# Chunk outputs turned by DMA transposes instead of matmuls, and expert products and value projections as 32-column matmuls

## The edit

- `pe_otr` is gone. The sync engine issues two DMA transposes for each chunk (outputs, then row sums) to new SBUF tiles; VectorE adds the two halves, sums four copies of the row sums, and normalises from SBUF, now in the third slot of the next chunk.
- Each matmul of the expert products and of the value projections becomes four of 32 columns.
- In `pe_slot` expert products and value projections come first, ahead of the query, key and gate work; VectorE's copy of a finished expert product comes first in its slot too.
- Constants for the old turn go, and the one statistics matmul takes its ones from `gx`.

```diff
+    def turn_out(self, sy, q):
+        S = self.S
+        sy.wait_ge(S["oev"], q + 1)
+        sy.dma_start_transpose(out=self.sb["ot"][:], in_=self.outs()
+                               ).then_inc(S["ott"], 16)
+        sy.dma_start_transpose(out=self.sb["zt"][:], in_=self.zs()
+                               ).then_inc(S["ott"], 16)
...
                 if MMS[i + 1] // 32 > MMS[i] // 32:
                     self.spill_m(sy, MMS[i] // 32)
+                if c % 8 == 0 and i >= 8:
+                    self.turn_out(sy, i // 8 - 1)
...
         for kt in range(8):
-            last = pe.matmul(self.BK["F1"][:, 0:512],
-                             xt[:, kt, th * 128:(th + 1) * 128],
-                             self.wslice(2, kt, dc * 512, 512),
-                             start=(kt == 0), stop=(kt == 7))
+            for r in range(0, 128, 32):
+                x0 = th * 128 + r
+                last = pe.matmul(self.BK["F1"][r:r + 32, 0:512],
+                                 xt[:, kt, x0:x0 + 32],
+                                 self.wslice(2, kt, dc * 512, 512),
+                                 start=(kt == 0), stop=(kt == 7))
...
-    def pe_otr(self, pe, q):
-        S = self.S
-        self.f1_acquire(pe, F1["otr", q])
-        pe.wait_ge(S["oev"], q + 1)
-        F, last = self.BK["F1"], None
-        for i in range(4):
-            pe.matmul(F[:, i * 66:i * 66 + 64],
-                      self.outs()[:, i * 128:(i + 1) * 128],
-                      self.sb["id2"][:], start=True, stop=True)
-            last = pe.matmul(F[:, i * 66 + 64:i * 66 + 66],
-                             self.zs()[:, i * 128:(i + 1) * 128],
-                             self.sb["c32"][:], start=True, stop=True)
-        last.then_inc(S["f1_full"], 1)
...
-        mm = pe.matmul(self.BK["F0"][:, 0:512], self.AR[:, a:a + 128],
-                       self.AR[:, w:w + 512], start=(kt == 0),
-                       stop=(kt == 31))
+        mm = None
+        for r in range(0, 128, 32):
+            mm = pe.matmul(self.BK["F0"][r:r + 32, 0:512],
+                           self.AR[:, a + r:a + r + 32],
+                           self.AR[:, w:w + 512], start=(kt == 0),
+                           stop=(kt == 31))
...
     def pe_slot(self, pe, b, c):
-        if c % 8 == S_OTR and 8 * b + c // 8 >= 1:
-            self.pe_otr(pe, 8 * b + c // 8 - 1)
+        for j in range(MMS[b * SLOTS + c], MMS[b * SLOTS + c + 1]):
+            self.pe_mm(pe, j)
+        if b + 1 < NB and c in S_V:
+            self.pe_v(pe, b + 1, S_V.index(c))
...
     def dve_norm(self, dv, q):
...
-        dv.wait_ge(S["f1_full"], F1["otr", q] + 1)
+        dv.wait_ge(S["ott"], 32 * (q + 1))
...
-        dv.reciprocal(rz[:, 0:4], self.BK["F1"][:, 64:64 + 3 * 66 + 1:66])
+        dv.reduce_sum(rz[:, 4:8], self.sb["zt"][:, :, 0:128:32], axis=AXX)
+        dv.tensor_tensor(of[:], ot[:, :, 0:64], ot[:, :, 64:128], ALU.add)
+        dv.drain()
+        dv.reciprocal(rz[:, 0:4], rz[:, 4:8])
...
     def dve_slot(self, dv, b, c):
...
-        if c % 8 == S_OTR and 8 * b + c // 8 >= 1:
+        i = b * SLOTS + c
+        if MMS[i + 1] // 32 > MMS[i] // 32:
+            self.dve_mev(dv, MMS[i] // 32)
+        if c % 8 == S_NORM and 8 * b + c // 8 >= 1:
             self.dve_norm(dv, 8 * b + c // 8 - 1)
```

More of the change, by code:

```diff
@@ L42 @@
 SLOTS = 64
-S_OTR = 1
+S_NORM = 2
 S_LN = 2
@@ L65, in slot_cost @@
             cost += {"qk": 4.0, "v": 8.0, "gl": 2.0}[what]
-    if c % 8 == S_OTR:
-        cost += 1.0
     if b + 1 < NB:
@@ L114, in f1_items @@
         for c in range(SLOTS):
-            if c % 8 == S_OTR and 8 * b + c // 8 >= 1:
-                at["otr", 8 * b + c // 8 - 1] = n
-                n += 1
             if b == 0:
@@ L134, in f1_items @@
                     n += 1
-    at["otr", 127] = n
-    at["stat"] = n + 1
+    at["stat"] = n
     return at
@@ L156 @@
     "wout0", "wout1", "win0", "win1", "win2", "win3",
-    "pro_full", "pro_free", "qdup", "var", "rstd", "xn", "xt", "xts0", "xts1", "st", "exp", "av", "oev",
+    "pro_full", "pro_free", "qdup", "var", "rstd", "xn", "xt", "xts0", "xts1", "st", "exp", "av", "oev", "ott",
     "f0_full", "f0_free", "f1_full", "f1_free", "mst0", "mst1",
@@ L258, in gpsimd @@
         S, sb, dram, AR = self.S, self.sb, self.dram, self.AR
-        g.memset(sb["ones"][:], 1.0)
         g.memset(sb["onesb"][:], 1.0)
-        g.memset(sb["c32"][:], 1.0 / 32)
         for par in range(2):
@@ L336, in load_m @@
             sy.wait_ge(S["av"], 2048)
-            sy.wait_ge(S["f1_free"], F1["otr", 127] + 1)
         else:
@@ L387, in sync @@
                     self.spill_m(sy, MMS[i] // 32)
+                if c % 8 == 0 and i >= 8:
+                    self.turn_out(sy, i // 8 - 1)
+        self.turn_out(sy, 127)
         self.load_m(sy, 1)
@@ L648, in pe_slot @@
                 self.pe_qk(pe, b + 1, S_QK.index(c))
[L649 to L652, removed]
     def tensor(self, pe):
@@ L689, in tensor @@
                 n = 32 * e + i
-                if n == N_OTR:
-                    self.pe_otr(pe, 127)
                 if n == N_STAT:
@@ L694, in tensor @@
                     pe.wait_ge(S["stin"], 1)
-                    pe.matmul(self.BK["F1"][:, 0:2], sb["ones"][:],
+                    pe.matmul(self.BK["F1"][:, 0:2], sb["gx"][:],
                               sb["small"][:, 2:4], start=True, stop=True
@@ L804, in dve_norm @@
     def dve_norm(self, dv, q):
-        S, rz = self.S, self.sb["rz"]
+        S, rz, ot, of = self.S, self.sb["rz"], self.sb["ot"], self.sb["of"]
         b, qc = q // 8, q % 8
-        dv.wait_ge(S["f1_full"], F1["otr", q] + 1)
+        dv.wait_ge(S["ott"], 32 * (q + 1))
         if qc == 0 and 1 <= b <= NBO:
             dv.wait_ge(S["yst"], 16 * 2 * b)
+        dv.reduce_sum(rz[:, 4:8], self.sb["zt"][:, :, 0:128:32], axis=AXX)
+        dv.tensor_tensor(of[:], ot[:, :, 0:64], ot[:, :, 64:128], ALU.add)
         dv.drain()
-        dv.reciprocal(rz[:, 0:4], self.BK["F1"][:, 64:64 + 3 * 66 + 1:66])
+        dv.reciprocal(rz[:, 0:4], rz[:, 4:8])
         dv.drain()
-        last = None
         for i in range(4):
@@ L816, in dve_norm @@
             th = i % 2
-            last = dv.scalar_tensor_tensor(
-                self.y(th)[:, c:c + 64], self.BK["F1"][:, i * 66:i * 66 + 64],
+            dv.scalar_tensor_tensor(
+                self.y(th)[:, c:c + 64], of[:, i, :],
                 rz[:, i:i + 1], self.xn(b, th)[:, c:c + 64],
                 ALU.mult, ALU.add)
-        last.then_inc(S["f1_free"], 1)
     def dve_ystat(self, dv, b):
@@ L871, in dve_gates_out @@
         dv.tensor_tensor(g3, g3, rb, ALU.mult)
+        dv.memset(gx[:], 1.0)
     def dve_slot(self, dv, b, c):
         S = self.S
-        if c % 8 == S_OTR and 8 * b + c // 8 >= 1:
+        i = b * SLOTS + c
+        if MMS[i + 1] // 32 > MMS[i] // 32:
+            self.dve_mev(dv, MMS[i] // 32)
+        if c % 8 == S_NORM and 8 * b + c // 8 >= 1:
             self.dve_norm(dv, 8 * b + c // 8 - 1)
-        if c == S_OTR + 1 and b >= 1:
+        if c == S_NORM and b >= 1:
             self.dve_ystat(dv, b - 1)
@@ L899, in dve_slot @@
                 self.dve_v(dv, b + 1, S_V.index(c))
-        i = b * SLOTS + c
-        if MMS[i + 1] // 32 > MMS[i] // 32:
-            self.dve_mev(dv, MMS[i] // 32)
         if b == 8 and c == 60:
@@ L937, in vector @@
         dv.wait_ge(S["init"], 1)
-        dv.wait_ge(S["ident"], 16)
-        dv.tensor_add(sb["id2"][:], sb["ident"][:, 0:64],
-                      sb["ident"][:, 64:128])
         self.dve_ln(dv, 0)
@@ L998, in _build @@
                 ("AR", [128, AR_N], BF16), ("wg", [128, 8 * NE], BF16),
-                ("ident", [128, 128], BF16), ("ones", [128, 128], F32),
-                ("id2", [128, 64], BF16), ("onesb", [128, 32], BF16),
-                ("c32", [128, 2], BF16),
+                ("ident", [128, 128], BF16),
+                ("onesb", [128, 32], BF16), ("ot", [128, 4, 128], BF16),
+                ("zt", [128, 4, 128], BF16), ("of", [128, 4, 64], F32),
                 ("small", [128, 16], F32), ("lst", [128, 24], F32),
-                ("mv", [128, 4], F32), ("rz", [128, 4], F32),
+                ("mv", [128, 4], F32), ("rz", [128, 8], F32),
                 ("yst", [128, 6 * 64], F32), ("lg", [128, NTO * NE], F32),
```

## The program it belongs to

```python
xn = _layernorm(x, axis=-1)                      # x: (4, 4096, 1024)
x = x + attn(xn, Wq, Wk, Wv) + ffn(xn, w_gate, w_in, w_out)

def attn(x, Wq, Wk, Wv):                         # H = 16 heads
    Q = (x @ Wq.T).reshape(H, b, s, dkh)         # K and V likewise
    scores = jnp.einsum('hbqd,hbkd->hbqk', Q, K)
    atten = jax.nn.softmax(scores, axis=-1)
    out = jnp.einsum('hbqk,hbkd->hbqd', atten, V).reshape(b, s, -1)
    y = out + x
    return (y - mu) / jnp.sqrt(var + EPS)        # mean and variance over a whole batch

def ffn(x, w_gate, w_in, w_out):                 # 8 experts, the two best of each token
    for e in range(E):                           # no function between the two products
        y = y + gates[:, e:e + 1] * ((x @ w_in[e].T) @ w_out[e].T)
```

## The kernel as it stood

| | |
|---|---|
| time, median of 3 | 3243.55 us (3242.97 to 3244.21) |
| profiled execution, its own time | 3259.18 us |
| its span | 3257.6 us |
| TensorE busy | 3197.0 us, 98% |
| ScalarE busy | 2010.2 us, 62% |
| VectorE busy | 955.5 us, 29% |
| DMA, mean rate | 93 GB/s |

### One profiled run, no edit

How to read it: one execution, slowest core, us unless ns; L and a number is a source line. 1 busy time by engine, 2 the same in 40 slices (tenths; PEclk the granted TensorE clock), 3 DMA queues, 4 the chain that set the end, 5 groups by cost and what they waited for, 6 DMA issues and landing times.

```text
span 3257.6 us, 69686 instructions; the slowest of 8 cores (3236.3 to 3257.6 us)
## 1 busy us (share of the span) xinstructions
PE 3197.0 (98%) x26498; PEld 1225.0 (38%) x26498; DVE 955.5 (29%) x2038; ACT 2010.2 (62%) x2100; POOL 179.5 (6%) x338
## 2 busy tenths in 40 slices
PE   6999999999999999999999999999999999999999
PEld 3334343433333333334343434343433333344444
DVE  3313131313132222222231313131313211355644
ACT  3667776777777777777777777777777777300000
POOL 1000100000000000000000000000000000000000
PEclk8899999999999999999999999999999999999999
DMA  9262737464554546372627273736354446422312
GB/s 171 57 113 63 125 77 117 85 106 96 89 109 79 107 77 119 60 124 57 117 53 132 54 125 64 123 67 111 79 96 81 83 87 146 109 65 65 93 43 104
DMA packets 112427, 303.90 MB, mean 93 GB/s; under 512 B 10736, under 2 KB 48624, under 8 KB 103920
## 3 DMA queue, kind: packets, MB, share of 16 engines
q0 software_dynamic: 53504, 207.69, 39.6%
q1 hardware_dynamic: 58608, 91.77, 9.0%
HBM read 465.67 MB, written 33.55 MB: 153 GB/s over the span
## 4 chain that ended last, share of the span: by engine, by line
PE 91%; issue 3%; ACT 2%; DVE 2%; DMA 1%; DVEq 0%; POOL 0%; ACTq 0%; POOLq 0%
PE P_F L573 27%; PE P_O L603 16%; PE P_S L587 16%; PE P_S L704 11%; PE P_F L528 8%; PE P_O L614 6%; PE P_F L539 4%; PE P_F L704 3%; ACT AR L430 2%; DMA AR<-wvT 1%; PE P_F L551 1%; PE P_F L499 1%; DVE yst L830 0%; DVE lst L718 0%; DVE lst L717 0%
## 5 line engine op out<-in xcount | busy, mean ns | idle before, releaser
L430 ACT ACTIVATE AR<-P_S 128x1024 bf16<-128x1024 f32 x2048 | 1981.4, 1022 | 794.2 <-PE P_S L589 791.1
L573 PE MATMUL P_F<-AR 128*128 128x512 bf16 x4096 | 1046.4, 381 | 1.3 <-DVE AR L839 0.5
L587 PE MATMUL P_S<-AR 64*128 64x512 bf16 x2048 | 636.9, 384 | 28.2 <-ACT AR L430 26.2
L589 PE MATMUL P_S<-AR 64*128 64x512 bf16 x2048 | 638.8, 385 | 0.0
L603 PE MATMUL P_O<-AR 128*32 128x512 bf16 x8192 | 635.5, 387 | 0.9 <-DVE AR L802 0.7
L573 PEld LDWEIGHTS P_F<-AR 128*128 128x128 bf16 x4096 | 346.8, 97 | 518.6 <-issue 241.9
L614 PE MATMUL P_O<-AR,onesb 128*32 128x512 bf16 x4096 | 401.8, 382 | 0.0
L704 PE MATMUL P_S<-AR 128*128 128x512 bf16 x1640 | 362.4, 379 | 1.1 <-DVE AR L839 1.1
L587 PEld LDWEIGHTS P_S<-AR 64*128 64x128 bf16 x2048 | 146.3, 93 | 479.7 <-issue 472.5
L246 POOL DMA_DIRECT2D AR<-win x256 | 138.0, 546 | 2598.4 <-PE P_F L573 2593.4
L801 DVE CAST AR<-P_O 128x512 bf16<-128x512 f32 x128 | 88.5, 692 | 653.2 <-PE P_O L614 653.2
(11 more groups left out here) (85 smaller groups left out, 1104.6 us busy)
## 6 DMA issues: line engine op xcount, KB each, us to landing
AR<-win POOLq DMA_DIRECT2D x256, 512.0 KB, 9.4
AR<-wout POOLq DMA_DIRECT2D x64, 1024.0 KB, 16.3
AR<-xb SPq DMA_DIRECT2D x48, 512.0 KB, 11.2
md<-AR SPq DMA_DIRECT2D x128, 128.0 KB, 7.8
AR<-md SPq DMA_DIRECT2D x8, 2048.0 KB, 13.8
out<-AR SPq DMA_DIRECT2D x16, 512.0 KB, 2.6
AR<-AR SPq DMA_DIRECT2D x30, 256.0 KB, 4.1
xtd<-AR SPq DMA_DIRECT2D x8, 512.0 KB, 7.6
```

The lines of the kernel that those rows point to most:

```text
L430: ac.activation(AR[:, o:o + 1024], self.pS[n % 2][:, 0:1024], AF.Exp, bias=-EXPS).then_inc(S["exp"], 1)
L573: mm = pe.matmul(self.BK["F0"][:, 0:512], self.AR[:, a:a + 128], self.AR[:, w:w + 512], start=(kt == 0), stop=(kt == 31))
L587: pe.matmul(self.pS[n % 2][:, 0:512], AR[0:64, k0:k0 + 128], AR[0:64, q0:q0 + 512], start=True, stop=True)
L589: pe.matmul(self.pS[n % 2][:, 512:1024], AR[64:128, k0:k0 + 128], AR[64:128, q0:q0 + 512], start=True, stop=True).then_inc(S["st"], 1)
```

## Expected

TensorE was taken to bound the kernel, with 91% of the chain that ends last. Matmul step 80 us plus turn 31 us made 111 us, less some 15 us for ScalarE: 3147 us, 3105 to 3270 in 8 of 10 cases.

## Measured

The kernel now needs 7.1% more time.

The changed kernel takes 3478.16 us in the median against 3243.6 us for the kernel before. The ratio of the two is 1.0705, with a 95% interval of 1.0689 to 1.0722: some 229 us slower. (Runs in which one half of the chip ran at a visibly lower clock than the other are left out of every ratio, and so of the 229 us, while 3478.16 us is the median of all five runs.) The profiled execution has a span of 3469.7 us on its slowest core.

What follows compares the result with a forecast made beforehand.

Steps and rivals of the forecast that it cites:

- VectorE should wait a little in some chunks, and TensorE seldom: At each chunk's transposes: VectorE wants them about two slots of 2.70 us after its copy; a 128 KB store lands in 7.8 us.
- The slow way that the prediction named: Transposes land one after the other, VectorE held 8 us beyond slack, TensorE 2 us per chunk: 256 us, some 3400; slower 0.25.
- the 16 us feared: In the slow case, the two transposes of a chunk land one after the other, in some 16 us.
- The matmul term: On TensorE, the 0.11 us step from 32 to 128 columns goes in about 730 of 1024 slots: 80 us.
- 15 us for ScalarE: Taken off the gain for slots in which ScalarE's exponentials will now be waited for: some 15 us.
- The turn: At a chunk's end, the turn holds TensorE 0.24 us; removing it from 128 chunks saves 31 us.

## Looking back

### Why the prediction was wrong

The forecast was 3147 us and faster, 3105 to 3270 us in 8 of 10 cases; measured were 3478.16 us, slower by 7%.

**The main cause.** The two transposes of a chunk are not there when VectorE asks for them. They share the DMA engines with the loads of expert weights, and in the changed kernel both have landed 6.8 us after the first issue in the median and 15.2 us at nine tenths, against 3.7 us where nothing else is under way. VectorE asks 3.0 us after its copy in the median. It waits 767.9 us in 104 of 128 chunks, and what stands behind that wait in its program, the emptying of two PSUM banks and the layer norm that ScalarE needs, comes late; TensorE, which needs both, is idle for 305 us where it was 57. With the turn alone changed to transposes, and the matmuls as before, the kernel took 3520.08 us. With the changed kernel's transposes asked for four slots later it took 3240.86 us, and with the weight loads cut to a sixteenth 3230.19 us (one run). The first shows that the transposes bring the loss, the second that it lies in VectorE's wait, the third that the loads are what makes the wait long.

**The step that failed** is "VectorE should wait a little in some chunks, and TensorE seldom", and both sizes in it were wrong. The slack was taken as two slots of 2.70 us, 5.4 us. But VectorE does not keep to the slots: it asked 3.0 us after its copy in the median and within 1 us in 40 of 128 chunks, while a pair of transposes took 3.6 us at the least. The landing was held against a plain store of 128 KB, which took 7.8 us, and that row was put aside because the store starts together with weight loads. The transposes do too: in 92 of 128 chunks a load of expert weights was under way beside them. Either error would have been enough for waits: had every pair landed 3.6 us after its issue, VectorE would by the trace still have waited some 240 us in 92 chunks, and with a slack of 5.4 us and the landings as they were some 470 us in 86. With light loads the wait was 360.2 us and cost little, so the late landings are what made the kernel slow.

The slow way that the prediction named came close: VectorE held long enough for TensorE to lose 2 us in each chunk, about 3400 us in all. TensorE's idle time grew by 248 us, 1.9 us for each chunk. The two transposes took less than the 16 us feared, though, and VectorE had less slack.

The Trainium skill states, in "DMA: Bandwidth & Descriptors", section "Issuing engines are not separate DMA queues", that DMAs issued by different engines run on the same 16 DMA engines and interleave. This case agrees: the weight loads are issued by GpSimd and the transposes by the sync engine, and taking most of the loads' bytes away brought the median landing of the outputs' transpose from 6.3 us to 2.9 us.

**What the prediction did not have** is that a wait of TensorE costs more than its length. Stretches at a granted clock of 0.50, that is 1.2 GHz, grew from 17 to 283 us, and TensorE worked in 165 of these 283 us, at half the rate: some 83 us lost beside the idle time. In one chunk of the changed kernel the clock fell during a wait of 6.63 us, and the matmul that ended it took 0.58 us instead of 0.38 us.

**The matmul term was right in kind and too large.** 80 us were forecast for the step from 32 to 128 columns in some 730 slots, less 15 us for ScalarE. The step is gone (0.33 us to 0.21 us from row sums to expert products). With the narrow matmuls and the new order alone, where the turn stays on TensorE and keeps a step in its own slots, the starts of the trace before leave 550 slots that go from row sums straight to an expert product and 60 to a value projection: 610 x 0.11 = 67 us. That kernel took 3219.2 us, a gain of 26 us. Of the missing 41 us some 14 belong to slots that were nearly as short as they get: a slot took some 2.4 us in the median even with little work for TensorE, so 71 slots with four or fewer steps of a product won nothing and 166 with five won 0.07 us of the 0.11. TensorE's longer waits for the exponentials rose from 26.2 to 45.4 us, another 19 us. No run divides the last 8.

**The turn** on TensorE was sized about right at 0.24 us in 128 chunks, 31 us. In the trace before, a slot with a turn and five steps of a product takes 2.70 us and one with five steps and no turn 2.49 us, so a turn costs 0.22 us, 28 us in all. The 3219.2 us of the kernel with the narrow matmuls alone less these 28 us would give 3191 us; the kernel that asks four slots later, less two single late landings that cost it 49 us, comes to 3192 us. Both are estimates. So with every transpose in time the kernel would have been faster, and inside the range, but by little more than half of what was forecast.

**Transposes as a transfer**: 2.9 and 2.8 us to landing for 128 KB each with light loads, beside 2.2 us for a plain store. The Trainium skill says in "Advanced Engine Details and Errata", section "X-Bar Transpose (TRN2)", that "TRN2 transpose DMAs are as fast as regular DMAs"; the run with light loads comes near that, 2.9 against 2.2 us.

### What to carry to other kernels

A short operation moved from a busy engine to the DMA engines takes the landing time under the kernel's own traffic, not that of an idle chip; read it from rows of transfers that start at the same moments, at nine tenths and not at the median, and place the consumer that far behind the issue. An engine that goes through its program in order asks when it gets there, not in the slot that the program names; so read the time at which it asks from a trace too. Here asking 15.4 us after the copy and not 3.0 us (medians) decided between 7% lost and nothing lost, with the same transfers. Then ask what stands behind the new wait in that engine's program: the trace named ScalarE and VectorE as those that TensorE waited for, and only the wait one step back named the DMA.

### What the runs showed of the hardware

- A DMA transpose from SBUF to SBUF of 128 KB made many small packets: the hardware queue rose from 58,608 to 197,872 packets for 256 transposes, 544 each, and from 9.0% to 17.0% of the 16 DMA engines' time. With the same packets and the result asked for four slots later, TensorE's slots took what they take without transposes (2.595 us in the median with six steps of an expert product).
- Issuing one held the sync engine for 1.2 us (outputs) and 1.3 us (row sums) in the median and 12 us at the most; a plain store of expert products mostly 0.32 us.
- Four 32-column matmuls over the same 512 columns took what one of 128 columns takes, 0.22 us, over runs of 24 in a slot. A change of shape cost about 0.1 us: from the last start of one shape to the first of the next it was 0.31 us in the median (32 to 128 columns, 128 columns to 64 rows, 64 rows to 32 columns, 32 columns to 64 rows), against 0.21 us from one run of 32-column matmuls to the next.
- VectorE could wait 360.2 us in 94 chunks, mostly a few us at a time, in a kernel that took 3230.19 us; 767.9 us in 104 chunks, most of it in waits of over 5 us, went with 3478.16 us.
